# Norm statistics first, Q and K of the first head pair spread over the tiles, and the 64-slot tile of the routed down product in two halves

### What is the reference?

```python
xn = layernorm(x)                                   # x: 8 x 2048 x 1024, float32
# attention: 16 heads of 64, each query sees the 128 keys before it, itself, and key 0; query 0 sees every key
Q, K, V = xn @ Wq.T + bq, xn @ Wk.T + bk, xn @ Wv.T + bv
attn = softmax(where(mask, Q @ K.T / 8, -1e9)) @ V @ Wo.T + bo
# FFN: 2 routed experts (top 1, weight w) and a shared one, hidden size 2048
hard = one_hot(argmax(xn @ W_router + router_bias))
routed = sum_e w[:, e] * ((silu(xn @ Wg[e]) * (xn @ Wu[e])) @ Wd[e])
shared = (silu(xn @ Sg) * (xn @ Su)) @ Sd
out = x + attn + routed + shared
```

### What does the change do?

In the first stage the order of the instructions changes on three engines, and on the queue of loads the last piece of V's weights goes ahead of the fourth tile of x. VectorE takes the statistics of two tiles ahead of the router's weights. The 16 products of Q and K for four tiles are given out, four after each of the next four tiles; those of the last four tiles stay in one piece at the end. In the last stage the 64-slot tile (two of the 34) is computed as two sums of 8 matmuls, one into rows 0 to 63 of the bank and one into rows 64 to 127, in turn; ScalarE copies the second sum out, and VectorE adds the two with two instructions in place of one.

```diff
 # TensorE
         for nt in range(NT):
-            if 2 <= nt < NT - 1:
+            if nt == 3:
+                transposes(3)
+                transposes(4)
+            elif 3 < nt < NT - 1:
                 transposes(nt + 1)
             first_v(nt)
...
-            if nt % 4 == 3:
-                for kind in ("q", "k"):
-                    for i in range(8):
-                        fill((kind, 0, nt // 4), i, i == 7)
+            if nt >= 4:
+                for i in range(4 * (nt % 2), 4 * (nt % 2) + 4):
+                    fill((("q", "k")[nt % 4 // 2], 0, nt // 4 - 1), i, i == 7)
+        for kind in ("q", "k"):
+            for i in range(8):
+                fill((kind, 0, 3), i, i == 7)
...
-            n = tile_rows(t)
             bank = pb[DB[j % 4]]
-            for f in range(16):
-                mm = pe.matmul(bank[0:n, :], hr[f][:, 128 * t:128 * t + n], down_weights(d, f),
-                               start=(f == 0), stop=(f == 15))
+            if t == NTS - 1:
+                for f in range(8):
+                    pe.matmul(bank[0:64, :], hr[f][:, 128 * t:128 * t + 64], down_weights(d, f),
+                              start=(f == 0), stop=(f == 7))
+                    mm = pe.matmul(bank[64:128, :], hr[f + 8][:, 128 * t:128 * t + 64], down_weights(d, f + 8),
+                                   start=(f == 0), stop=(f == 7))
+            else:
+                for f in range(16):
+                    mm = pe.matmul(bank[:], hr[f][:, 128 * t:128 * t + 128], down_weights(d, f),
+                                   start=(f == 0), stop=(f == 15))
 # VectorE
         def first_qk_evac(nt):
-            if nt % 4 == 3:
-                fill_evac(("q", 0, nt // 4))
-                fill_evac(("k", 0, nt // 4))
-
-        router_weights()
+            if nt >= 4 and nt % 2 == 1:
+                fill_evac((("q", "k")[nt % 4 // 2], 0, nt // 4 - 1))
+
+        stats(0)
         v.wait_ge(ident_in.sem, 16)
         v.tensor_copy(ident[:], identf).then_inc(set_vec.sem, set_vec.tick("ident"))
-        stats(0)
         shift(0)
         stats(1)
         shift(1)
+        router_weights()
         stats(2)
         shift(2)
         stats(3)
+        shift(3)
         for nt in range(1, NT):
-            if nt == 1:
-                first_v_evac(0)
-                shift(3)
-                stats(4)
-            elif nt + 2 < NT:
-                first_v_evac(nt - 1)
+            first_v_evac(nt - 1)
+            if 2 <= nt < NT - 2:
                 shift(nt + 2)
-            else:
-                first_v_evac(nt - 1)
-            if 2 <= nt < NT - 3:
+            if nt < NT - 3:
                 stats(nt + 3)
             first_qk_evac(nt - 1)
...
+            first.then_inc(half_vec.sem, half_vec.tick(j))
+            v.wait_ge(half_vec.sem, half_vec.at(j))
+            v.wait_ge(half_act.sem, half_act.at(j))
+            v.scalar_tensor_tensor(out=yout[j % NY][0:n, :], in0=yhalf[0:n, :],
+                                   scalar=slt[0:n, t, 1:2].bitcast(F32), in1=yout[j % NY][0:n, :],
                                    op0=ALU.mult, op1=ALU.add).then_inc(rd_vec.sem, rd_vec.tick(j))
 # ScalarE
         xnt_evac(0)
+        rstd(2)
         xnt_evac(1)
-        rstd(2)
         apply(2)
         rstd(3)
         xnt_evac(2)
         apply(3)
         rstd(4)
+        xnt_evac(3)
         apply(4)
         rstd(5)
-        for nt in range(3, NT):
+        for nt in range(4, NT):
+            if nt + 1 < NT:
+                apply(nt + 1)
             xnt_evac(nt)
             if nt + 2 < NT:
-                apply(nt + 2)
-            if nt + 3 < NT:
-                rstd(nt + 3)
+                rstd(nt + 2)
...
+        def upper_half(j):
+            s.wait_ge(rd_mm.sem, rd_mm.at(j))
...
+            s.copy(yhalf[0:64, :], pb[DB[j % 4]][64:128, :]).then_inc(half_act.sem, half_act.tick(j))
+
         for d in range(1, 2 * NG):
+            if d == NG + 1:
+                upper_half(NTS - 1)
             down_select(d)
+        upper_half(NJ - 1)
 # SyncE
         load_wv(2)
+        load_wv(3)
         load_tile(3)
-        load_wv(3)
```

More of the change, by code:

```diff
@@ L198, in emit @@
     yout = [part((e0, e1)[i // 4], 2048 * (i % 4), [512], F32) for i in range(NY)]
+    yhalf = part(e3, 0, [512], F32)
     tri = part(e3, 12288, [128])
@@ L271, in emit @@
     o0_mm, o0_vec = signal("o0_mm"), signal("o0_vec")
+    half_act, half_vec = signal("half_act"), signal("half_vec")
     rank_mm = signal("rank_mm")
@@ L856, in vector_program @@
         first_qk_evac(NT - 1)
+        fill_evac(("q", 0, 3))
+        fill_evac(("k", 0, 3))
         v.tensor_copy(padi, cst[:, 41:75]).then_inc(set_vec.sem, set_vec.tick("padi"))
@@ L1034, in y_evac @@
             n = tile_rows(t)
-            v.scalar_tensor_tensor(out=yout[j % NY][0:n, :], in0=pb[DB[j % 4]][0:n, :],
-                                   scalar=slt[0:n, t, 1:2].bitcast(F32), in1=zrow[j % NZ][0:n, :],
+            first = v.scalar_tensor_tensor(out=yout[j % NY][0:n, :], in0=pb[DB[j % 4]][0:n, :],
+                                           scalar=slt[0:n, t, 1:2].bitcast(F32), in1=zrow[j % NZ][0:n, :],
+                                           op0=ALU.mult, op1=ALU.add)
+            if t < NTS - 1:
+                first.then_inc(rd_vec.sem, rd_vec.tick(j))
+                return
+            first.then_inc(half_vec.sem, half_vec.tick(j))
[3 more added lines that the diff above has]
+                                   scalar=slt[0:n, t, 1:2].bitcast(F32), in1=yout[j % NY][0:n, :],
                                    op0=ALU.mult, op1=ALU.add).then_inc(rd_vec.sem, rd_vec.tick(j))
@@ L1205, in scalar_program @@
                 down_select(0)
+        def upper_half(j):
+            s.wait_ge(rd_mm.sem, rd_mm.at(j))
+            if j == NTS - 1:
+                s.wait_ge(dsel_vec.sem, dsel_vec.at(NG - 1))
+            else:
+                s.wait_ge(rd_vec.sem, rd_vec.at(NTS - 1))
+            s.copy(yhalf[0:64, :], pb[DB[j % 4]][64:128, :]).then_inc(half_act.sem, half_act.tick(j))
         for d in range(1, 2 * NG):
+            if d == NG + 1:
+                upper_half(NTS - 1)
             down_select(d)
+        upper_half(NJ - 1)
     def gpsimd_program(g):
```

### What does the profiler show before the change?

The page is one execution under the profiler, slowest core; times in us unless marked ns, Lnnn a source line. Parts: engine busy times, 40 slices in busy tenths (PEclk is TensorE's granted clock), DMA queues, the critical chain, the costliest instruction groups (busy, mean ns, idle before and its releaser), DMA issues.

```text
span 1031.9 us, 18989 instructions; the slowest of 8 cores (1025.4 to 1031.9 us)
## 1 busy us (share of the span) xinstructions
PE 987.7 (96%) x6835; PEld 501.4 (49%) x6835; DVE 430.6 (42%) x842; ACT 270.3 (26%) x508; POOL 298.8 (29%) x348
## 2 busy tenths in 40 slices
PE   2899999999999999999999999999999999999894
PEld 1454555555544444444454544455565565544342
DVE  3756566666643212121111111245455454646542
ACT  3753443455521111111021200012221222412110
POOL 3134545565402111000234422121000000075551
PEclk9999999999999999999999999999999999999998
DMA  9592111142049652450345464256667643199331
GB/s 261 153 229 52 23 22 23 23 63 43 2 76 159 46 49 41 69 96 1 108 133 147 138 146 125 82 92 140 103 118 123 102 66 60 21 202 234 115 133 51
DMA packets 33721, 99.81 MB, mean 97 GB/s; under 512 B 7360, under 2 KB 7648, under 8 KB 30944
## 3 DMA queue, kind: packets, MB, share of 16 engines
q0 software_dynamic: 16256, 66.38, 35.7%
q1 hardware_dynamic: 16944, 32.06, 9.9%
q10 hardware_dynamic: 432, 0.16, 0.1%
HBM read 123.45 MB, written 21.27 MB: 140 GB/s over the span
## 4 chain that ended last, share of the span: by engine, by line
PE 91%; DVE 3%; issue 2%; ACT 1%; another core or an unknown queue 1%; DMA 1%; DVEq 0%; POOL 0%; ACTq 0%; POOLq 0%
PE pb L632 11%; PE pb L642 11%; PE pb L568 11%; PE pb L604 11%; PE pb L380 10%; PE pb L579 9%; PE pb L663 9%; PE pb L601 5%; PE pb L389 3%; PE pb L348 2%; PE pb L437 2%; PE pb L452 2%; PE pb L395 1%; PE pb L491 1%; DVE xr L1051 1%
## 5 line engine op out<-in xcount | busy, mean ns | idle before, releaser
L380 PE MATMUL pb<-xr,e2gu 128*128 128x512 bf16 x512 | 126.5, 379 | 0.0
L568 PE MATMUL pb<-xr,e2gu 128*128 128x512 bf16 x512 | 120.3, 379 | 1.1 <-ACT e3a L1146 0.9
L663 PE MATMUL pb<-xr,hT 128*128 128x512 bf16 (+1 forms) x450 | 103.3, 382 | 5.4 <-DVE xr L1051 5.4
L579 PE MATMUL pb<-xr,e2gu 128*128 128x512 bf16 x448 | 105.8, 379 | 0.0
L1202 ACT ACTIVATE hT<-pb 128x512 bf16<-128x512 f32 (+3 forms) x105 | 44.2, 422 | 231.7 <-PE pb L632 231.7
L974 DVE TENSOR_TENSOR hT<-hT,pb 128x512 bf16<-128x512 bf16 x56 | 38.5, 687 | 144.0 <-PE pb L579 141.2
L1152 ACT ACTIVATE misc<-pb 128x512 bf16<-128x512 f32 (+1 forms) x128 | 68.2, 584 | 109.8 <-PE pb L437 109.8
L1026 DVE TENSOR_TENSOR hT<-hT,pb 128x512 bf16<-128x512 bf16 (+3 forms) x105 | 48.9, 466 | 107.1 <-PE pb L642 100.8
L1280 POOL TENSOR_TENSOR misc<-misc 128x512 bf16<-128x512 bf16 x64 | 72.5, 1134 | 71.6 <-ACT misc L1152 71.0
L981 DVE TENSOR_TENSOR misc<-pb,misc 128x512 f32<-128x512 f32 x32 | 22.1, 692 | 149.9 <-PE pb L604 144.5
L1175 ACT ACTIVATE hT<-pb 128x512 bf16<-128x512 f32 x64 | 38.2, 598 | 167.0 <-PE pb L568 167.0
(11 more groups left out here) (210 smaller groups left out, 1391.8 us busy)
## 6 DMA issues: line engine op xcount, KB each, us to landing
e2gu<-GUs POOLq DMA_DIRECT2D x16, 512.0 KB, 9.5
misc<-x SPq DMA_DIRECT2D x32, 256.0 KB, 3.0
z<-misc SPq DMA_DIRECT2D x32, 256.0 KB, 2.6
e<-GUr POOLq DMA_DIRECT2D x8, 1024.0 KB, 9.1
e2gu<-GUr POOLq DMA_DIRECT2D x8, 1024.0 KB
hT<-x SPq DMA_DIRECT2D x10, 512.0 KB, 5.6
e2gu<-Wqk POOLq DMA_DIRECT2D x8, 512.0 KB, 5.2
e3a<-Dr POOLq DMA_DIRECT2D x8, 512.0 KB, 11.3
```

Of the source, the lines that this page charges most:

```text
L380: mm = pe.matmul(bank[:], wqk[it % 2][:, 0 if kind == "q" else 1, i, :], xnT[:, i, 512 * n:512 * (n + 1)], start=(i == 0), stop=(i == 7))
L568: mm = pe.matmul(pb[GB[k % 4]][:], gu[f % 4][:, 0, td, :], xnT[:, td, 512 * n:512 * (n + 1)], start=(td == 0), stop=(td == 7))
L579: mm = pe.matmul(pb[UB[k % 4]][:], gu[f % 4][:, 1, td, :], xnT[:, td, 512 * n:512 * (n + 1)], start=(td == 0), stop=(td == 7))
L663: mm = pe.matmul(bank[0:n, :], hr[f][:, 128 * t:128 * t + n], down_weights(d, f), start=(f == 0), stop=(f == 15))
```

### How long did it take before?

| what | before |
|---|---|
| measured time, median of 3 (range) | 1035.92 us (1035.55 to 1038.31) |
| profiled execution: its time, span of its slowest core | 1033.46 us, 1031.9 us |
| spans of the 8 cores | 1025.4 to 1031.9 us |
| TensorE busy | 987.7 us (96%) |
| VectorE, ScalarE, GpSimd busy | 430.6, 270.3, 298.8 us |
| chain that ended last, TensorE's share | 91% |

### Faster or slower?

Run time went down by 0.91%.

| | before | after |
|---|---|---|
| first comparison, median of 5 runs each | 1036.97 us | 1027.52 us |
| ratio, 95% interval | | 0.9909 (0.9892 to 0.9927) |
| second comparison, in a later session | 1035.43 us (17 runs) | 1027.20 us (6 runs) |
| ratio, 95% interval | | 0.9927 (0.9900 to 0.9954) |
| profiled execution: its time, span of its slowest core | 1033.46, 1031.9 us | 1026.45, 1024.9 us |

The kernel became faster: by 9.45 us in the first comparison and by 0.73%, about 7.5 us, in the second. A few long runs are left out of the intervals and not of the medians. The slowest core was core 1 before and core 7 after.

A forecast was written before the change was run, and what follows sets the result against it. TensorE was taken to set the time behind both changed stretches; 3 us (start) + 3 (V stage) + 0.9 (end) = 6.9, less load collisions 6.5 us, giving 1029.4 us, range 1026.4 to 1032.6.

The forecast's parts named there:

- What the first stage gives up is passed on one for one: From 80 us almost to the end TensorE is always busy, so time saved in the first stage shortens the kernel equally.
- VectorE can begin near 7, 3 us off the third transposes: Start: VectorE's first statistics begin near 7 us instead of 10.24, taking 3 us off the third transposes, at 21.44 before.
- should not hold it: Start: the last piece of V's weights, now one transfer earlier, should not hold the chain that moves about 3 us.
- With four products a tile TensorE sets the pace: V stage: TensorE has more work per period than VectorE or ScalarE; 3 us gained from 4.25 us of holes plus new wait.
- The paired transposes cost a new wait of 1 to 2 us: V stage: doing the fourth and fifth transposes together adds a wait of 1 to 2 us, counted within the 3 us gained.
- For the first of the two split tiles nothing is gained: Down product: the first 64-slot tile gains nothing, as the next group waits for a weight copy of 3.35 us.
- 0.9 us at the end: Down product, last 64-slot tile: 1.73 us gained by halves overlapping, one more addition of 0.74 us paid, 0.9 us net.

### Why was the prediction right, and where its terms were off?

**The main cause of the measured outcome** is the first stage. Attention begins at 75.2 us (mean of eight cores) in place of 80.35, and from there to the down product every core runs the same 869.4 to 869.8 us as before. That is 5.2 us; with the end of the kernel 6 us, and 6.9 for the median core over the runs of the second comparison. With the first stage alone changed the median core was 5.3 us shorter than before. Within the stage (means of eight cores) the third tile's transposes come 3.7 us earlier, 2.2 us of that are lost again until the fifth tile's transposes, and 3.7 us are gained from there to attention, where the products of Q and K are spread.

**"What the first stage gives up is passed on one for one": right.** It is those 869.4 to 869.8 us, on all eight cores in both kernels.

**"VectorE can begin near 7, 3 us off the third transposes": right in mechanism, too small.** The first statistics had waited for the constants until 9 to 11 us; now they begin when x lands, at 5.3 to 7.0 us, and the third transposes come 3.7 us earlier.

**The sum counted those 3 us in full as a gain of the stage, and the last weights of V "should not hold it": this step missed.** With only the statistics put ahead of the router's weights, the third transposes came 3.7 us earlier and attention only 1.0. The gap was eaten within four tiles: the fourth tile's transposes came only about 1 us earlier. The last weights of V came up to 2.0 us late for the first V product, and the fourth tile's shift sat in VectorE's queue behind the first evacuation of V, which had to wait until GpSimd had cast those weights and then filled the tensor V with zeros and ones, 1.5 to 2.3 us past the end of the product. The early start is worth more with the change's other moves (shift ahead of the evacuation, ScalarE's new order, V's weights one transfer earlier). Which of these carries how much was not tried one by one.

**"With four products a tile TensorE sets the pace", and 3 us gained net of the pairing's wait: right in mechanism, too large.** In the stretch where Q and K are spread, TensorE is busy for 36.09 of 36.10 us on one core, before for 13.25 of 14.47 in each period of another. From the fifth transposes to attention the kernel before took 49.8 us on every core; the changed one takes 45.3 where the clock stays high and 46.5 to 46.6 where it falls. With the lumps put back alone attention began 2.9 us later, at 78.1; about 2.7 of that is the lumps at an equal clock. But the forecast's term also bears the paired wait, and from the third transposes to attention there are 57.7 us in place of 59.2: 1.5 us gained and not 3.

**"The paired transposes cost a new wait of 1 to 2 us": mis-sized, and its price left out a term.** The wait is 2.5 us: ScalarE copies the fourth tile out of PSUM (1.01 us) before it scales the fifth (1.24 us), and TensorE has nothing else in between. After it the granted clock fell to the lower of its two levels, 1.2 GHz, on five of eight cores (0.79 as the mean of 28 to 36 us), which cost these cores 1.3 us until attention. There attention began at 75.4 to 76.8 us, on the other three at 73.3 to 73.6; the rest of that difference was there before the clock fell, as x and the weights arrive at different times. With the two transposes apart the wait broke into two of at most 0.8 us, no core's clock fell, attention began at 73.0, and the median core was 8.4 us shorter than before, against 6.9 with the whole change in another comparison. From the third transposes to the fifth are then 10.3 us in place of 11.6. So the pairing gives back about 2 us of what the stage gains. The Trainium skill's page "TensorE: Matmul & The Clock Gate", in "Part 1: The HAM clock gate", says that "the default state is throttled, and activity releases the throttle", and that the monitor runs freely, so that the point of change depends on its phase. The trace agrees with both: on one core the first eight V products behind the idle start took 3.62 us and the third eight 1.89; and behind one and the same 2.49 us wait on every core the clock fell on five of them in one run, on six in another, and on three with the 64-slot tile put back.

**"For the first of the two split tiles nothing is gained": right.** Eight pairs took 1.9 us in place of 3.5, and TensorE then stood 1.76 us for the copy of the next group's weights; from this tile's start to the next tile's are 3.68 us on most cores with and without the split. The Trainium skill's page "TensorEngine Tiling (Array Packing)", section "Key Properties", says that different tiles can load weights and multiply in parallel; the trace agrees, with both matmuls of each pair starting within 0.01 us.

**"0.9 us at the end": right, a little large.** Half of the tile's 3.46 us less one more addition of 0.74 is 0.99 us, which the forecast wrote as 0.9. From the last tile's first matmul to the end of the span are 15.8 us in place of 16.6: 0.8 us, in the whole change and with the split alone.

**The size of the whole.** The forecast was 6.5 us, from 1035.92 to 1029.4; the first comparison gave 9.45, the second about 7.5. In the first stage two errors went opposite ways: the third transposes gained 3.7 us and not 3, and the way from there to attention 1.5 and not 3. That the sum of the first stage and the end, 6 us where 6.9 were added up, lies near the forecast is in part luck. The rest is in the slowest core, which sets the time. Before the change cores 1 and 3 had median spans of 1031.0 and 1031.5 us in the second comparison and the others 1026.1 to 1028.6; after it 1023.1 and 1025.4 against 1017.9 to 1021.7. On such cores the weight copies of VectorE and ScalarE in the second half of the down product begin up to 3.1 us later than on the others, counted from the last matmul of the tile before. These rows are the kernel before on core 1, and then on core 4, where the copy follows at once:

```profile
966.82 0.38 PE L663 MATMUL pb<-xr,a 128*128 128x512 bf16 x1
...
970.37 3.35 DVE L1051 COPY xr<-e2gu 128x6144 bf16 x1 [5.63 <-remote]
```

```profile
968.80 0.38 PE L663 MATMUL pb<-xr,a 128*128 128x512 bf16 x1
...
969.29 3.35 DVE L1051 COPY xr<-e2gu 128x6144 bf16 x1 [2.56 <-PE pb L663]
```

What holds them is open: no experiment touched it, and the profile names only another core or an unknown queue. It comes in both kernels and on changing cores (1 and 3 before, 7 and 5 after), so it spreads the comparison by some microseconds; that it has nothing to do with the change is likely and not shown.

### What carries over to other kernels?

An engine that starts earlier passes nothing on by itself: follow the next three or four tiles through every engine's queue, and look for an instruction that stands behind one waiting for the slow engine's first result, or for a setup that another engine does only after late data: here filling V with constants, behind the cast of the last weights. Work that is given out in lumps starves the other engines and then is starved by them; in small equal parts it let TensorE run without a hole here. Splitting a short tile over both column halves of the array halves its time, but count the gain only where nothing else, such as a weight copy of fixed length, runs beside it; and price a wait of TensorE with the time at the low clock behind it, 1.3 us here.

### What did the runs show of the hardware?

- A wait of 2.5 us of TensorE, with 0.6 us of transposes ahead of it, was followed by a fall of the granted clock to 1.2 GHz on five of eight cores in one run of the change, six in another, three with the first stage alone and all eight with the lumps back; on one core eight transposes then took 1.01 us in place of 0.61 and eight V products 3.19 in place of 1.89, and until attention the fall cost 1.3 us. Two waits of at most 0.8 us in its place left it at 2.4 GHz on all eight.
- Pairs of 64-column matmuls with different weights and different moving data, both with all 128 rows and into the two halves of one PSUM bank, ran at the rate of one: a pair every 0.215 us.
- ScalarE copied rows 64 to 127 of the bank to partitions 0 to 63 in 0.58 us while VectorE read rows 0 to 63 of the same bank in 0.74 us, no longer than before.
